# Two attention stages joined at their seam, and a loop over sequences written out

## The edit

The middle two sequences of the main attention are written out like the first and the last. The packed stage's input tile, its first set of weights and biases, the bias of the main values and the accumulator get memory that both stages share. In the last sequence, the main attention loads the packed stage's first input and weights into it, and it ends without treating its last group; the packed stage copies that accumulator, inverts, normalises and stores it in between its own first steps. The clearing of the packed operands is cut into fewer, larger pieces and divided between VectorE and GpSimd.

```diff
 def take_turns(engine, turn):
-    turn(0, True, False)
-    with engine.Fori(1, BATCH - 1) as b:
-        turn(b, False, False)
-    turn(BATCH - 1, False, True)
+    for b in range(BATCH):
+        turn(b, b == 0, b == BATCH - 1)
 GROUP = 4
...
     STEPS = plan.STEPS
...
-        xT = m.sb("xT", [P, DC, SEQ])
-        w = {n: m.sb(f"w{n}", [P, DC, DIM]) for n in "zqkv"}
+        xT = keep.xT
+        w = {"z": m.sb("wz", [P, DC, DIM]), **keep.w}
         bias = {n: m.sb(f"bias_{n}", [P, DC]) for n in "zqk"}
-        bias_v = m.sb("bias_v", [P, GROUPS])
+        bias_v = keep.bias_v
...
-        acc = m.psum("acc", SEQ)
+        acc = keep.acc
...
                 def load_xT(b):
                     sp.dma_start(xT[:, :, :].rearrange("p c t -> p (c t)"), d["xn2T"][bass.ds(b * P, P), :]).then_inc(xT_in, 16)
+
+                def load_next():
+
+                    sp.dma_start(xT[:, :, :].rearrange("p c t -> p (c t)"), d["xn2T"][0:P, :]).then_inc(next_in, 16)
+                    for n in "qkv":
+                        sp.dma_start(w[n][:, :, :], halves(d[f"l1_causal_w{n}"])).then_inc(next_in, 16)
+                        sp.dma_start(keep.bias[n][:, 0, :], d[f"l1_causal_bias_{n}"]).then_inc(next_in, 16)
                 def store_parts(b, c):
                     for n, name in enumerate("qk"):
...
                             spread_denominators(b * GROUPS + g - 1)
                         if g == 0 and not last:
                             load_xT(b + 1)
+                        elif g == 0:
+                            load_next()
                         if not (last and g + 1 == GROUPS):
                             maxima_rows((g + 1) % GROUPS, b * GROUPS + g + 1)
                         if g > 0:
...
                 load_heads(stack_in[0], GROUP, 2 * GROUP)
                 maxima_rows(0, 0)
                 take_turns(sp, turn)
-                take_denominators(BATCH * GROUPS - 1)
-                spread_denominators(BATCH * GROUPS - 1)
-                store_result(BATCH - 1, GROUPS - 1)
-                sp.wait_ge(result_out, BATCH * GROUPS * 16 * GROUP)
+                sp.wait_ge(result_out, (BATCH * GROUPS - 1) * 16 * GROUP)
+                sp.wait_ge(next_in, 16 * 7)
             @block.tensor
             def _(pe):
...
                         maxima_joined()
                     do_test(0, *x)
                 take_turns(dve, turn)
-                take_context(BATCH * GROUPS - 1)
-                invert(BATCH * GROUPS - 1)
-                normalise(BATCH * GROUPS - 1, GROUPS - 1)
 class Packed:
...
     other = lambda h: (HIGH, LOW)[h % 2]
...
-        xT = m.sb("xT", [P, DC, SEQ])
+        xT = keep.xT
...
-        w = {n: m.sb(f"w{n}", [P, 2, DC, DIM]) for n in "qkv"}
-        bias = {n: m.sb(f"bias_{n}", [P, 2, DC]) for n in "qkv"}
+        w = {n: [keep.w[n], m.sb(f"w{n}", [P, DC, DIM])] for n in "qkv"}
+        bias = keep.bias
...
+        main_den = m.sb("main_den", [P, GROUP * SEQ // P])
+        main_context, main_result = sum_early[0], sum_late
         rden = m.sb("rden", [P, SEQ])
...
-        acc = m.psum("acc", SEQ)
-
...
+        acc = keep.acc
+
...
                         if has_den:
                             spread_denominators(h, n * MH + h - 2)
                         if h == 3:
+                            if n == 0:
+                                sp.wait_ge(main_result_out, 16 * GROUP)
                             if not now.first:
                                 store_result(n, *now.before)
                             load_residual(now)
-                load_xT(0, 0)
-                for n in "qkv":
-                    sp.dma_start(w[n][:, 0, :, :], halves(d[f"l1_{NAMES[0]}_w{n}"])).then_inc(first_in[n], 16)
-                    sp.dma_start(bias[n][:, 0, :], d[f"l1_{NAMES[0]}_bias_{n}"]).then_inc(first_in[n], 16)
                 for a, name in enumerate(NAMES):
-                    for n in "qkv" if a == 1 else "":
-                        sp.dma_start(w[n][:, a, :, :], halves(d[f"l1_{name}_w{n}"])).then_inc(weights_in, 16)
-                        sp.dma_start(bias[n][:, a, :], d[f"l1_{name}_bias_{n}"]).then_inc(weights_in, 16)
                     sp.dma_start(w_out[:, a, :, :], halves(d[f"l1_{name}_w_out"])).then_inc(weights_in, 16)
                     sp.dma_start(bias_out[:, a, :], d[f"l1_{name}_bias_out"]).then_inc(weights_in, 16)
+                sp.wait_ge(main_context_ready, 1)
+                sp.dma_start(d["den"], main_context[HD:P:32, :]).then_inc(main_den_out, 16)
+                sp.dma_start(w["v"][1][:, :, :], halves(d[f"l1_{NAMES[1]}_wv"])).then_inc(weights_in, 16)
+                sp.dma_start(bias["v"][:, 1, :], d[f"l1_{NAMES[1]}_bias_v"]).then_inc(weights_in, 16)
+                sp.wait_ge(main_den_out, 16)
+                sp.dma_start(main_den[:, :], d["den"].rearrange("j (r n) -> (j r) n", n=GROUP * SEQ // P)).then_inc(main_den_in, 16)
+                for n in "qk":
+                    sp.dma_start(w[n][1][:, :, :], halves(d[f"l1_{NAMES[1]}_w{n}"])).then_inc(weights_in, 16)
+                    sp.dma_start(bias[n][:, 1, :], d[f"l1_{NAMES[1]}_bias_{n}"]).then_inc(weights_in, 16)
                 sp.dma_start(w_o[:, :, :], halves(d["l1_wo"])).then_inc(weights_in, 16)
                 sp.dma_start(b_o[:, :], on_all_partitions(d["l1_bo"])).then_inc(weights_in, 16)
+                sp.wait_ge(main_rden_ready, 1)
+                sp.dma_start(d["rden"].rearrange("j (r n) -> (j r) n", n=GROUP * SEQ // P), main_den[:, :]).then_inc(main_rden_out, 16)
+                sp.wait_ge(main_rden_out, 16)
+                for j in range(GROUP):
+                    sp.dma_start(rden[32 * j:32 * j + HD, :], d["rden"][j, :].partition_broadcast(HD)).then_inc(main_rden_in, 16)
+                sp.wait_ge(main_result_ready, 1)
+                for j in range(GROUP):
+                    h = (GROUPS - 1) * GROUP + j
+                    at = d["contextT"][(BATCH - 1) * P + (h % 8) * HD:(BATCH - 1) * P + (h % 8) * HD + HD, (h // 8) * SEQ:(h // 8 + 1) * SEQ]
+                    sp.dma_start(at, main_result[32 * j:32 * j + HD, :]).then_inc(main_result_out, 16)
                 maxima_row(0, 0, plans[0].first_tests.index(("rows", 0, 0)) + 1)
                 sp.wait_ge(unit_used, plans[0].units_before(0))
                 load_xT(0, 1)
...
                     if n == "v":
                         for t in range(4):
                             for c in range(DC):
-                                last = pe.matmul(tile[:, t * DIM:(t + 1) * DIM], xT[:, c, (4 * half + t) * P:(4 * half + t + 1) * P], w["v"][:, a, c, :], start=c == 0, stop=c == DC - 1)
+                                last = pe.matmul(tile[:, t * DIM:(t + 1) * DIM], xT[:, c, (4 * half + t) * P:(4 * half + t + 1) * P], w["v"][a][:, c, :], start=c == 0, stop=c == DC - 1)
                     else:
                         for chunk in range(QC):
                             for c in range(DC):
-                                last = pe.matmul(tile[:, chunk_at(chunk)], w[n][:, a, c, half * P:(half + 1) * P], xT[:, c, chunk_at(chunk)], start=c == 0, stop=c == DC - 1)
+                                last = pe.matmul(tile[:, chunk_at(chunk)], w[n][a][:, c, half * P:(half + 1) * P], xT[:, c, chunk_at(chunk)], start=c == 0, stop=c == DC - 1)
                     last.then_inc(unit_done, 1)
                 def maximum(h, u):
...
                             do_test(n, before, *x)
                         for unit in units:
                             if unit == ("q", 0):
-                                pe.wait_ge(xT_in, n * 16 + 32)
+                                pe.wait_ge(xT_in, n * 16 + 16)
                             project(now.next[0], *unit)
                         for x in beside_weighing:
                             do_test(n, before, *x)
...
                             weigh((s, n * MH - 1), [(MH - 1, BLOCK - 1), (MH - 2, ST - 1)], plan.units_before(n))
                 counts["unit"], counts["test"] = Count(0), Count(0)
-                pe.wait_ge(xT_in, 16)
                 tests = list(plans[0].first_tests)
                 for unit in Packed.FIRST_UNITS:
-                    pe.wait_ge(first_in[unit[0]], 32)
                     project(0, *unit)
                     if unit == ("v", 0):
-                        pe.wait_ge(rows_cleared, 1)
+                        pe.wait_ge(rows_cleared, 2)
                     if unit in Packed.FIRST_UNITS[2:]:
                         for x in tests[:4]:
                             do_test(0, 0, *x)
                         tests = tests[4:]
                 pe.wait_ge(weights_in, 16 * N_WEIGHTS)
+                pe.wait_ge(main_context_ready, 1)
                 for a, half in [(a, half) for a in range(2) for half in range(DC)]:
                     for c in range(DC):
                         last = pe.matmul(acc[:, a * DC + half:a * DC + half + 1], w_out[:, a, c, half * P:(half + 1) * P], bias["v"][:, a, c:c + 1], start=c == 0, stop=c == DC - 1)
```

(50 more changed lines are left out.)

## What the kernel has to compute

```python
def _forward(hidden_states, ...):                                  # [4, 1024, 256]
    q, k, v = (hidden_states @ W + b for each)                     # 16 heads of 16
    scores = q @ k^T / sqrt(16) * sigmoid(hidden_states @ cg_W + ...)
    ctx = softmax(scores) @ v
    causal_ctx = _mha(hidden_states, hidden_states, ca_..., 4)     # 4 heads of 64
    ctx = ctx * (1.0 - CAUSAL_W) + causal_ctx * CAUSAL_W
    meta_ctx = _mha(ctx, ctx, mc_..., 4)
    ctx = ctx * (1.0 - META_W) + meta_ctx * META_W
    return ctx @ Wo + bo
x = x + _L0_attn_ref(...) + _L0_ffn_ref(...)
x = x + _L1_attn_ref(xn, ...) + _L1_ffn_ref(xn, ...)
```

## The kernel as it stood

| what | value |
|---|---|
| median of 3 runs (lowest, highest) | 3447.51 us (3446.24, 3452.39) |
| the profiled execution's own time | 3452.33 us |
| its span in the profile | 3450.6 us |
| TensorE matmul busy | 2927.7 us (85%) |
| VectorE busy | 2352.8 us (68%) |
| ScalarE busy | 1411.6 us (41%) |
| GpSimd busy | 765.6 us (22%) |

### Profiler output for the unedited kernel

How to read it: one execution, slowest core, us unless ns; L and a number is a source line. 1 busy time by engine, 2 the same in 40 slices (tenths; PEclk the granted TensorE clock), 3 DMA queues, 4 the chain that set the end, 5 groups by cost and what they waited for, 6 DMA issues and landing times. The chain is left out here.

```text
span 3450.6 us, 43343 instructions
## 1 busy us (share of the span) xinstructions
PE 2927.7 (85%) x14696; PEld 1653.7 (48%) x14697; DVE 2352.8 (68%) x3835; ACT 1411.6 (41%) x1627; POOL 765.6 (22%) x493
## 2 busy tenths in 40 slices
PE   6723799766999997998998999985999999999986
PEld 4412688656999992232232222222444444444533
DVE  5558466456767766777776777753687787777683
ACT  1110233223555531555555555562344444444331
POOL 2210355502444442011011001001222212122120
PEclk9965899957999996899999999997999999999998
DMA  3110244452333224440441332101011011111011
GB/s 110 54 69 0 74 97 110 55 198 68 77 64 63 59 34 82 69 66 11 75 66 40 50 63 48 29 18 48 13 35 47 11 47 47 35 32 59 8 47 62
DMA packets 123757, 193.31 MB, mean 56 GB/s; under 512 B 36509, under 2 KB 86578, under 8 KB 117168
## 3 DMA queue, kind: packets, MB, share of 16 engines
q1 hardware_dynamic: 96848, 156.66, 17.6%
q0 software_dynamic: 26752, 34.64, 6.2%
HBM read 128.51 MB, written 61.08 MB: 55 GB/s over the span
## 5 line engine op out<-in xcount | busy, mean ns | idle before, releaser
L2063 DVE TENSOR_REDUCE main_neg_max_half<-main_test 128x1 f32<-128x512 f32 x1024 | 655.6, 687 | 208.9 <-PE main_test L1879 204.6
L1985 ACT ACTIVATE main_probs<-main_score 128x1024 f32<-128x1024 f32 x512 | 521.0, 1024 | 370.1 <-PE main_score L1889 367.6
L1879 PE MATMUL main_test<-main_k_stack,main_q_stack 96*128 96x512 bf16 x1024 | 414.6, 407 | 69.6 <-DVE main_neg_max_half L2063 36.5
L2715 DVE TENSOR_REDUCE packed_neg_max_half<-packed_test 128x1 f32<-128x512 f32 x512 | 332.0, 687 | 131.0 <-PE packed_test L2448 125.5
L2595 ACT ACTIVATE packed_probs<-packed_score 128x1024 f32<-128x1024 f32 x256 | 262.6, 1026 | 386.4 <-PE packed_score L2467 383.1
L1879 PEld LDWEIGHTS main_test<-main_k_stack,main_q_stack 96*128 96x128 bf16 x1024 | 99.1, 97 | 531.5 <-DVE main_neg_max_half L2063 469.2
L1889 PE MATMUL main_score<-main_q_stack,main_k_stack 98*128 98x512 bf16 x1024 | 312.0, 388 | 10.6 <-issue 4.6
L1901 PE MATMUL main_acc<-main_probs,main_v 128*32 128x512 f32 x2048 | 281.6, 623 | 12.4 <-DVE main_context L2047 7.1
L2479 PE MATMUL packed_acc<-packed_probs,packed_v 128*64 128x512 f32 x1024 | 260.9, 616 | 0.0
L2448 PE MATMUL packed_test<-packed_k_a,packed_q_a 128*128 128x512 f32 x512 | 204.2, 440 | 40.0 <-DVE packed_neg_max_half L2715 31.5
L2660 POOL TENSOR_TENSOR packed_q_a<-packed_raw_q,packed_q_a 64x1024 fp32r<-64x1024 f32 x32 | 76.4, 2387 | 637.2 <-DVE packed_k_a L2712 589.9
(11 more groups left out here) (400 smaller groups left out, 6126.0 us busy)
## 6 DMA issues: line engine op xcount, KB each, us to landing
keep_ffn_w_raw<-in_l_w SPq DMA_DIRECT2D x16, 1024.0 KB, 7.1
keep_ffn_w_raw<-in_l_w SPq DMA_DIRECT2D x24, 512.0 KB, 4.3
main_q_stack<-scratch_q_parts SPq DMA_DIRECT2D x42, 256.0 KB
main_k_stack<-scratch_k_parts SPq DMA_DIRECT2D x42, 256.0 KB
packed_rden<-scratch_rden SPq DMA_DIRECT2D x32, 256.0 KB, 3.4
scratch_q_parts<-main_parts SPq DMA_DIRECT2D x8, 768.0 KB, 3.8
scratch_k_parts<-main_parts SPq DMA_DIRECT2D x8, 768.0 KB, 5.9
scratch_xn<-linattn_xn SPq DMA_DIRECT2D x4, 1024.0 KB, 6.6
```

The source lines that it names most:

```text
L1879: pe.matmul(take_test()[:, :], q_stack[0:STACK, h, t * P:(t + 1) * P], k_stack[0:STACK, h, chunk_at(chunk)], start=True, stop=True).then_i ...
L1985: act.activation(probs[t % 2][j][:, :], take_unit()[:, :], ACT.Exp).then_inc(unit_used, 1)
L2063: dve.tensor_reduce(neg_max_half[:, x // QC, x % QC:x % QC + 1], take_test()[:, :], AX.X, ALU.max, negate=True).then_inc(test_used, 1)
L2715: dve.tensor_reduce(neg_max_half[:, u // QC, u % QC:u % QC + 1], take_test()[:, :], AX.X, ALU.max, negate=True).then_inc(test_used, 1)
```

## Measured

New time over old: 0.9897, so faster.

The changed kernel takes 3413.5 us (median of four runs, 3410.7 to 3416.4) against 3448.6 us for the kernel before (median of four, 3446.2 to 3452.4): a ratio of 0.9897, 95% interval 0.9880 to 0.9914, so 35.1 us faster. The two profiled executions differ by 36.0 us of span, and it is this 36.0 that the traces can divide.

What follows compares the result with a forecast made beforehand. It took the seam, where nothing heavy runs for 51.3 us, and one loop back edge as the removable time: 33 minus 2 plus 5 gives 36 us, so 3411.5 us, 8 in 10 between 3401 and 3424.

Steps and rivals of the forecast that it cites:

- 33 at the seam: Between main and packed attention: loading ahead, late normalisation and shared clears save about 33 us, within 26 to 35.
- 2 given back: Packed stage's start: the last group's normalisation, after the first sixteen tests in VectorE's order, costs about 2 us.
- 5 from the loop: Main attention's middle two sequences: straight code removes TensorE's 4.62 us idle at the back edge once, about 5 us.
- The chain it named: Packed start: two projections of 3.6 us, key reading 1.1, two copies, two subtracts of 2.34; first test near 2364.5.
- GpSimd's clears take between 7.3 us at VectorE's rate and 18.7 at the rate of its subtract: Packed start: four GpSimd memsets of 64x2048, without a measured row; the slower rate puts the first test near 2373.
- The allowance for them: At the seam: the likeliest saving was put at about 33 us, with GpSimd's clear time in between its two estimates.
- the steps themselves do not change: Main attention's middle two sequences: apart from the removed back edge, written-out steps should not change; no size given.
- longer code might make TensorE wait for instructions in every group: Middle two sequences: waits of 4.6 us in each of eight groups, 37 us, ending near 3449; no separate chance given.
- 3.6 us for the projection: Start of the packed stage: each of the two projections ahead of the first test was taken at 3.6 us.

## Afterwards

### Why the prediction was right in its sum, and where its steps missed

The main cause of the 35.1 us is the seam between the two attentions: from the start of the last weighing to the first normalised head of the packed stage the trace shows 144.2 us instead of 175.7, 31.5 of the 36.0 us by which the profiled executions differ. It was a chain of three things in a row, each of which TensorE or ScalarE waited for: the last group's trip through memory and store, the load of input and weights, and the clears. Put back alone into the changed kernel, each lengthened that way: the last group by 16.9 us (ratio of the time to the kernel before 0.9954 instead of 0.9897), the clears by 13.4 (0.9950), the load by 9.2 (0.9924).

The prediction was 36 us, from 33 at the seam, 2 given back and 5 from the loop. The seam with what it gives back was right, 31 forecast and 31.5 measured; the 5 from the loop was not. In the two traces the nine groups in which TensorE works on the looped sequences gained 0.2 us together. Most of the rest came from stretches that the change does not touch: 2.0 us ahead of the main attention's first context copy and 3.0 in its first two groups, less 1.4 at the end. That the sum came out within 1 us is therefore in part luck.

- That the seam gives 26 to 35 us up to the first test, likeliest about 33: it gave 34.6 (53.27 to 18.66). The chain it named is the one that the trace shows: two projections of 3.67 and 3.60 us, ScalarE's reading and copies, GpSimd's two subtracts, 15.7 us from the start of the first projection to the first test.
- That GpSimd's clears take between 7.3 us at VectorE's rate and 18.7 at the rate of its subtract: they take 4 x 1.80 = 7.2, and nothing waits for them. The allowance for them, some 2 us off the seam's 35, was too large. GpSimd's clears ran beside VectorE's, and they take the same 1.80 us whether VectorE clears or not. The Trainium skill, "SBUF — State Buffer", section "Who interferes with whom", says that a VectorE instruction with at most one SBUF input outside the two-port modes does not contend with GpSimd; the trace agrees with that in these rows.
- That 2 us come back from the normalisation in VectorE's order: the two passes are there (1.22 and 0.75 us), and the way from the first test to the first score grew by 2.4 us (26.9 to 29.3). In VectorE's order the passes add 1.0 us and not 2.0, as VectorE idled there for 0.8 us before. Another 0.7 stands in the trip of the row maxima through memory, which now comes behind the result's four stores. With the last group put back both are gone, and the way is 28.1. The last 0.7 is in the first tests: TensorE is idle for 5.17 us ahead of them instead of 2.78, and runs them at a granted clock of 0.59 instead of 0.78.
- That straight code removes one idle stretch of 4.62 us: shown. The interval with the back edge, from one context copy to the next, takes 67.3 or 67.4 us in five kernels written out, 71.3 to 71.6 in three with the loop. That this makes the kernel 5 us faster is not shown.
- That the steps themselves do not change: this step missed. The eleventh interval takes 64.6 us in the three kernels with the loop and 65.8 to 68.6 in the five written out; its granted clock is 1.00 in the kernel before and 0.95 in the changed one. Other intervals moved both ways: the one two ahead of the back edge takes 64.5 to 66.1 us with the loop and 67.0 to 67.3 without, the next one 61.2 and 59.5. Over the nine intervals from the third to the eleventh, writing out gained between nothing and 2.8 us (566.0 to 566.5 with the loop, 563.7 to 566.3 without). With the loop alone written out, the time was 0.9991 of before with an interval that reaches 1.0002. So the loop's share of the whole is not resolved, by the times or by the traces, and why those intervals moved stays open.
- That longer code might make TensorE wait for instructions in every group: not so. In the changed kernel, and in the one with the loop alone written out, TensorE's matmuls wait in the main attention only for VectorE and ScalarE.

One thing the prediction did not say: the parts are not independent. The three parts put back singly add up to 42.5 us at the first test, more than the 34.6 that they give together. By the rows, two overlaps account for the 7.9 us. The clears overlap with the load and the projections: changed alone in the kernel before they bring the first test 10.7 us forward, where putting them back into the changed kernel moves it by 15.1, 4.3 us more. And either of the two waits ahead of the first projection puts TensorE on its lower clock (6.29 us with the last group put back, 6.39 with the load, 5.40 before, where both stand, against 3.67 in the changed kernel). So this cost is paid twice in the sum (2.6 and 2.7 us) and only once before (1.7), 3.6 us more. The prediction took 3.6 us for the projection, which holds only because both waits went.

### What to carry to other kernels

At a seam between stages, follow the chain from the last matmul of one to the first of the next, and take out every link: each part that stayed here cost 9 to 17 us at the seam, and the one part that was changed alone, the clears, brought the first test 10.7 us forward where putting it back cost 15.1, because the next wait takes over. Load the next stage's first tiles into space that the old stage has finished with, let the old stage's last group end beside the new stage's first products, and give clears to an engine that idles there, in few large pieces. A loop's back edge shows as one idle stretch without a releaser. Writing the loop out took 4 us from the group where the one back edge stood; what the whole kernel gets of it has to be read over all groups of the loop, and here it was between nothing and 2.8 us.

### What the runs showed of the hardware

- A clear's time goes with the elements in a partition and not with the partitions: VectorE takes 0.91 us for 64x1024 and for 1x1024, GpSimd 1.80 us for 64x2048 and for 1x2048 (float32).
- After an idle stretch TensorE's next projection ran at a lower granted clock: after 16 us without a matmul at 0.60 (6.29 us for eight matmuls of 512 columns), after 6.8 us idle also at 0.60 (6.39 us), and 1.00 us behind the last weighing at 1.00 (3.67 us). The two values of 0.60 are means over 7 us, most of it at the lower level, 1.2 GHz. The Trainium skill, "TensorE: Matmul & The Clock Gate", section "What's actually happening", says that the throttled clock of 1.2 GHz is the default and that activity releases it; the traces agree: the second projection takes 3.60 us in all three kernels, also behind the two slow first ones.
- Groups of the same work take 64.6 us at a granted clock of 1.00 (kernel before, 1707.0 to 1771.6) and 67.1 at 0.97 (changed kernel, 1701.5 to 1768.6). The order of work does not settle which groups have the lower clock. Kernels that differ only at the seam differ here too: the first interval takes 65.8 us at 1.00 in the changed kernel and 67.3 at 0.97 in the one with the clears put back, the eleventh 68.6 at 0.95 and 65.8 at 1.00. What decides it was not tried.
